# Another static interleaving of two graphs' steps on four engines of a graph network kernel

### What does this kernel compute?

```python
h = relu(layernorm(x))
x = x + L0(adj, h)   # two GAT layers, the first with 4 heads of 128, masked softmax attention, elu
h = relu(layernorm(x))
x = x + L1(h, adj)   # 3 layers: masked softmax attention, layernorm, ffn 256-1024-256 with gelu, layernorm
h = relu(layernorm(x))
x = x + L2(h, adj)   # one masked softmax attention
h = relu(layernorm(x))
x = x + L3(h, adj)   # h = x W^T + b; softmax(mask(h attn h^T)) h; elu

def attention(x, mask, a, b):            # additive attention in L0, L1, L2
    e = leaky_relu(x @ a[:, None] + (x @ b)[None, :], 0.2)
    return softmax(where(mask, e, -inf)) @ x
```

### What does the change do?

`BEHIND` and `ORDER` get other values. No instruction is added, removed or altered; what changes is the order in which each engine takes the steps of the two graphs, and how far unit 1 reaches into the next turn.

```diff
--- before.py
+++ after.py
@@ -68,16 +68,16 @@
 
 STEPS = steps_of()
 
-BEHIND = {"PE": 2, "DVE": 1, "ACT": 2, "POOL": 2}
+BEHIND = {"PE": 7, "DVE": 5, "ACT": 2, "POOL": 5}
 ORDER = {
-    "PE": ("10010000100011100011001010101011000101101011011000011101010100010110010101010110111001001010"
-           "01100100011010101010010111100101010100110100011010110010111011000010101101100101011101011111"),
-    "DVE": ("00100011011000100010110010001010101110100110111100000110100100101101001110011101101000001100"
-            "10111011110010110010000000101001010011001110110101100010010110101100011101101011011110101111"),
-    "ACT": ("10000100101001100011011001000010111001110011011001101001000101100110010001111011000110111100"
-            "00001011000101101001011001110100010011101100011010011100101100110000110101100111110111011011"),
-    "POOL": ("10000010011101110000001011111011101101010100100000101001100001100010001010110101100101001000"
-             "11000111011011001101000110100111001011001111001110100000001001111000011100011110011111111111"),
+    "PE": ("11111001010001001011001010110001100100011011101110100110001010101000001101101010011101001110"
+           "01010110011001001010101101001100101010001101000111010101101011101001000101010111101001011010"),
+    "DVE": ("11000111011100010000101011010100010010110011110011101100001010011111010110001000001110000100"
+            "01110101001011011111100100000011000011111010011111010000011110001000101001111001110101111001"),
+    "ACT": ("10001000101001100011101100010001010011101110110101001100001110000100110100111100100111001100"
+            "01001110100100101111000011010110010101100110000110100001111010110110010110101001101110111011"),
+    "POOL": ("10010001101101000110001101101010001010110011100011101011000101101010110000101111001101100011"
+             "10100010001001000110110100101000001010111000011011101110110000010011111101101100100011101111"),
 }
 
 
```

### Where does the old version spend its time?

The page is one execution under the profiler, slowest core; times in us unless marked ns, Lnnn a source line. Parts: engine busy times, 40 slices in busy tenths (PEclk is TensorE's granted clock), DMA queues, the critical chain, the costliest instruction groups (busy, mean ns, idle before and its releaser), DMA issues.

```text
span 3518.0 us, 50525 instructions
## 1 busy us (share of the span) xinstructions
PE 3178.1 (90%) x14552; PEld 2373.1 (67%) x14552; DVE 2035.1 (58%) x7394; ACT 1785.9 (51%) x3015; POOL 1375.7 (39%) x1504
## 2 busy tenths in 40 slices
PE   6899988999889997899888998889988899889997
PEld 5667666776667666676666766766666766677675
DVE  6744577446664457644576445764457545585445
ACT  4554456444664436544465453654436544365543
POOL 3444343442443424344243452434425344252541
PEclk9999999999999999999999999999999999999999
DMA  5000000001000010000000000000000000000000
GB/s 178 1 1 1 19 31 1 1 1 35 16 1 1 1 43 7 1 1 12 32 7 1 1 19 26 7 1 1 19 26 7 1 1 19 26 7 1 1 1 13
DMA packets 34961, 49.79 MB, mean 14 GB/s; under 512 B 2128, under 2 KB 24400, under 8 KB 34640
## 3 DMA queue, kind: packets, MB, share of 16 engines
q1 hardware_dynamic: 34640, 46.03, 4.0%
HBM read 37.64 MB, written 8.39 MB: 13 GB/s over the span
## 4 chain that ended last, share of the span: by engine, by line
PE 62%; issue 16%; DVE 14%; ACT 5%; POOL 1%; DVEq 0%; DMA 0%; ACTq 0%; SPq 0%; POOLq 0%
PE ring L713 47%; PE ring L792 9%; DVE junk L990 4%; DVE Z L1007 2%; PE ring L700 2%; PE ring L707 2%; PE ring L828 2%; DVE junk L968 1%; ACT Z L606 1%; DVE ring L996 1%; ACT Z L616 1%; ACT HT L551 1%; ACT Z L637 1%; DVE stats L925 1%; DVE G L1028 1%
## 5 line engine op out<-in xcount | busy, mean ns | idle before, releaser
L713 PE MATMUL ring<-HT,FW 128*128 128x512 f32 x1536 | 672.7, 594 | 37.6 <-ACT HT L551 37.6
L713 PEld LDWEIGHTS ring<-HT,FW 128*128 128x128 f32 x1536 | 287.9, 190 | 382.5 <-issue 376.3
L477 POOL TENSOR_TENSOR norm_c<-mv,c_neg 128x4 f32<-128x4 f32 x160 | 36.5, 228 | 1297.0 <-DVE mv L953 1297.0
L503 POOL TENSOR_TENSOR Z<-Z,MN 128x512 f32<-128x512 f32 x320 | 370.5, 1193 | 335.0 <-ACT Z L606 335.0
L616 ACT ACTIVATE Z<-Z,ab 128x512 f32<-128x512 f32 x576 | 366.8, 710 | 183.7 <-DVE Z L1007 183.6
L503 POOL TENSOR_TENSOR Z<-Z,MT 128x512 f32<-128x512 f32 x256 | 287.9, 1157 | 328.9 <-ACT Z L606 328.9
L1007 DVE TENSOR_TENSOR Z<-Z,ring 128x512 f32<-128x512 f32 x576 | 355.9, 682 | 60.5 <-PE ring L700 56.0
L606 ACT ACTIVATE Z<-ring,ab 128x512 f32<-128x512 f32 x576 | 347.0, 688 | 81.1 <-PE ring L700 81.1
L713 PE MATMUL ring<-FW,V 128*128 128x256 f32 x1536 | 366.9, 382 | 13.5 <-ACT G L551 9.3
L574 ACT ACTIVATE Z<-Z,norm_c 128x256 f32<-128x256 f32 x192 | 99.5, 588 | 523.7 <-POOL norm_c L480 523.7
L713 PE MATMUL ring<-FW,G 128*128 128x256 f32 x1536 | 362.9, 379 | 0.0
(11 more groups left out here) (137 smaller groups left out, 5321.0 us busy)
## 6 DMA issues: line engine op xcount, KB each, us to landing
Z<-in_adj SPq DMA_DIRECT2D x16, 1024.0 KB, 7.0
V<-in_x SPq DMA_DIRECT2D x16, 512.0 KB, 4.1
out<-Z SPq DMA_DIRECT2D x16, 512.0 KB, 3.3
FW<-in_L_gnn_W SPq DMA_DIRECT2D x6, 1024.0 KB, 11.0
W<-in_L_gnn_W SPq DMA_DIRECT2D x2, 512.0 KB, 8.8
s_row<-in_L_gnn_attn_w SPq DMA_DIRECT2D x6, 128.0 KB, 10.5
fb2row<-in_L_gnn_b SPq DMA_DIRECT2D x1, 384.0 KB, 5.4
g1row<-in_L_gnn_g SPq DMA_DIRECT2D x1, 384.0 KB, 5.8
```

The source lines that it names most:

```text
L503: pool.tensor_tensor(z[:, t, :], z[:, t, :], masks(u, n)[0][:, t, :], ALU.add).then_inc(S["masked"][u], 1)
L713: ins = pe.matmul(b[:, 0:width], lhs(k), rhs(k), start=(k == 0), stop=(k == chunks - 1))
```

### How fast was the old version?

| | |
|---|---|
| median of three runs | 3518.94 us (3518.70 to 3519.68) |
| the profiled execution, time and span | 3519.68 us, 3518.0 us |
| TensorE matmul busy | 3178.1 us, 90% |
| VectorE, ScalarE, GpSimd busy | 2035.1 (58%), 1785.9 (51%), 1375.7 us (39%) |
| DMA, mean over the span | 14 GB/s |
| mean granted TensorE clock | 0.974 |
| one turn, 1693 to 2124 us | 431 us, TensorE busy 390.83 us, clock 0.97 |

### What was expected?

The prediction took TensorE, busy in 90% of the span, as the bound. From 3518.9 us it took 18 us for the boundaries and 3 us for the heads, about 3498 us, in a range of 3472 to 3530 us.

### What happened to the run time?

The edit cost 0.57% of the run time.

The changed kernel took 3539.87 us (median of four runs, 3538.82 to 3540.86) against 3519.31 us for the kernel before on the same chip: a ratio of 1.0057, 95% interval 1.0040 to 1.0075. It is slower by 20.6 us, where 3498 us had been forecast. Its profiled execution took 3534.9 us with a span of 3533.1 us, so the two traces show 15.1 of those 20.6 us: the profiled execution was the changed kernel's fastest.

A forecast was written before the change was run, and what follows sets the result against it.

The forecast's parts named there:

- The boundary: At the turn's boundary: a's mask made during b's dot scores, about 2.5 us less at each of seven boundaries, 18 us.
- should cost nearly nothing: At the boundary: delaying b's dot reductions by the mask, as the last waits for the product that ends at 2190.87.
- The heads: Four attention heads: b's steps move ahead of a's, TensorE's order nears VectorE's; a little under 0.5 us a turn gained.
- The strongest way to slower: Second attention layer: a's neighbouring weights and gather, with waits, cost 4 us in each of eight turns, 32 us: 3533 us.
- Elsewhere TensorE's order hardly moves: Outside the boundary and the four attention heads: TensorE's order nearly unchanged, with no term in the sum.

### Why was the prediction wrong?

The forecast was 3498 us; the kernel took 3539.87 us against 3519.31 us.

**The main cause.** TensorE bounds the kernel, so each engine's order counts by the waits that it makes on TensorE. The new order removes waits at one place in the turn, the boundary, and makes new ones at others. In the two traces the boundary became 21.0 us shorter and the rest of the turns 35.5 us longer, of which 9.3 us lie in layer 2's feed-forward, 6.6 in the heads and the second attention layer, 5.8 at a's last max step and 5.3 between the boundary and b's first max step. Each of the other parts, put by itself into the kernel before, made it slower: the heads and second attention layer 3530.97 us (1.0031), layers 1 and 2 of the second block 3535.99 us (1.0041), the last part of the turn 3530.54 us (1.0028). The boundary by itself made it faster, 3510.99 us (0.9973). Not all of each loss is the order's own: 9.2 of the 16.0 us and 5.8 of the 10.5 us lie in the stretches where new waits came. The four differences (+10.9, +16.0, +10.5, -9.0 us against 3520.03 us) add up to +28.4 us, the change as a whole measured +20.6 us. The 8 us between them aren't traced to one cause; the largest piece is the boundary, at 191.1 us in the changed kernel where the four differences would give 207.3 us, and that piece is mostly TensorE's clock, below.

**The boundary: right in mechanism and sign, and close in size by luck.** The claim was that VectorE can make a's mask while TensorE forms b's dot scores, and that TensorE can put the mask's transposes into its wait for the exponentials, for about 2.5 us at each of seven boundaries. The waits of 4.24 and 2.31 us became 3.71 and 0.69 us, 2.15 us less, and only six of the seven boundaries had the wait for the mask. In time the boundary stretch fell from 26.64 to 22.84 us a turn within the changed kernel, but only to 25.30 us when the boundary was changed alone. The waits were equal in both; the 32 output products after them took 7.19 us in one and 9.63 us in the other, where the granted clock stood at 0.5 of 2.4 GHz for about the first half. Before, they took 8.83 us. Over the run TensorE's idle time in that stretch fell by 12.8 us in both kernels; its busy time fell by 8.1 us in the one and rose by 5.1 us in the other. So the order took 12.8 us of waits away, against the 18 forecast, and the rest of the 21.0 us is the clock. Two costs were put at nothing. The mask ahead of b's dot reductions, which "should cost nearly nothing", put the start of the probability transposes 0.35 us later after the start of the dot scores (11.62 us against 11.27), and the exponentials that ScalarE takes before a's first copies raised TensorE's wait for these from 0.81 to 1.29 us, 3.3 us in seven turns.

**The heads: wrong in sign.** The claim was that TensorE's order comes nearer to VectorE's and so gives 0.5 us a turn. From b's first max step to the next block the turn grew from 71.16 to 72.02 us, and a wait of 0.43 us came ahead of that step, behind ScalarE, which had waited 2.99 us for GpSimd. Swaps among the first heads traded waits (1.20 us at one of b's gathers went, 0.94 and 1.54 us at two transposes came) and from b.max0 to A.proj2 changed almost nothing, 35.25 against 35.32 us. What was lost behind that came from one pair: a's weights and gather of the second attention layer stand side by side, and TensorE waits 1.63 us between them for the subtraction and the exponential. With the new order of the second attention layer alone the piece around it went from 25.72 to 26.51 us a turn, exactly as in the changed kernel, which is 6.1 us in all; the kernel went to 3530.96 us (1.0039), the other 6 us in stretches that weren't reordered.

**The strongest way to slower named that pair, but overpriced it.** It said 4 us a turn, from a gather stretched to 5.15 us. The wait was 1.63 us, the gather took 3.74 us, and waits of 0.54 and 0.36 us of the piece went away; 0.8 us a turn was left. The 5.15 us had been misread: that gather's weights and the gather itself weren't neighbours, and its granted clock was 0.54 for the first 3.17 us and 1.00 after. The 3533 us that this way gave lies near the measured time by luck, as its 32 us came to 6 us and the rest of the loss came from steps that it didn't name.

**"Elsewhere TensorE's order hardly moves": the step that failed most.** The words are true, as between the second attention layer and the boundary only four neighbouring pairs of TensorE's steps are swapped, all in layer 2's feed-forward; but their cost was put at nothing without a look at what each step waits for, and the other engines' orders there weren't looked at. b's max step comes one feed-forward part earlier and waits 0.67 us for b's score columns from GpSimd; a's first down product then waits 0.61 us for ScalarE; and a's last down product, put behind b's transposes, delays a's rstd, which ScalarE awaits ahead of b's gelu, so that b's third feed-forward part waits 1.07 us. This costs 9.3 us in eight turns. That TensorE's order is its cause is shown by that order alone in the kernel before: all three waits came, the stretch grew by 15.0 us and the kernel took 3532.92 us (1.0038). With GpSimd's order put back in the changed kernel the stretch stayed long, 450.3 us against 446.3 in the changed kernel and 437.0 before.

**An engine that is never the bottleneck cost 5.8 us at one place.** GpSimd is busy 39% of the span and no sentence of the prediction was about it. Its new order takes graph b's scaling, 2.35 + 2.23 us, before graph a's rstd. Then VectorE waits 1.19 us, a's score columns are late, and TensorE waits 1.00 us instead of 0.26 us at a's last max step. With GpSimd's order put back, that wait was 0.25 us and the stretch 93.2 us again, from 99.1. But the same new order saved 4.0 us in layer 2's feed-forward, and the kernel with it put back took 3537.51 us, only 2.4 us less than the changed kernel.

**The clock moves the remainder.** Stretches with no reordered instruction changed between kernels by up to 6 us over the run. Sixteen matmuls of b's last gather took 3.64 us before and 4.44 us when only the second attention layer was changed, some 300 us earlier in the turn, with granted clocks of 1.00 and 0.82 over these matmuls. In both, TensorE had waited 4.4 us for VectorE a few us before. Over the span the mean granted clock was 0.974 before and 0.970 after, and 0.968 with the boundary alone. The Trainium skill, TensorE: Matmul & The Clock Gate, Part 1, says that the clock is throttled by default and that "activity releases the throttle". The rows agree: with the boundary alone changed, the granted clock was 0.50 and 0.51 over the 10 us that followed the 3.71 us wait and 1.00 after that, within the output products. What the traces do not settle is why one and the same wait is followed by half clock for longer in one kernel than in another; the runs show only that it moves when something earlier in the turn shifts TensorE's times.

### What carries over to other kernels?

When several engines run fixed interleavings of two independent streams, price each swap on each engine by what it makes the bottleneck wait for: first whether the step taken earlier has its input by then, then what the step pushed back was feeding. Look through the idle engines' orders too: a short step that another engine awaits (a four-column rstd) behind a long one (4.6 us of scaling) cost TensorE 0.74 us a turn here. But try the order as a whole, as GpSimd's new order gave 4.0 of these 5.8 us back elsewhere. Putting one engine's order back by itself can cost more than it gives: doing so on TensorE alone took the changed kernel to 3591.67 us, 1.0200 of before, since ScalarE then awaited the two results in the other order.

### What did the runs show of the hardware?

A change in one place moved time in stretches it did not touch, through TensorE's clock: sixteen matmuls took 3.64 us at a granted clock of 1.00 and 4.44 us at 0.82 when only a part some 300 us earlier was reordered, and the same 32 output products took 7.19 and 9.63 us in two kernels behind equal waits of 3.71 and 0.69 us. Local differences in stretches at full clock, on the other hand, came out the same alone and together within 0.1 us of 9 and of 6 (446.2 and 446.3 us; 99.1 and 99.1 us), as long as all four engines had the same order there; with GpSimd's order put back the first was 450.3 us.
